# A wide attention loop: maxima in halves over three banks, loads on ACT's queue, the inverse root on POOL, both heads' sums in one operation

## The edit

1. The two matmuls of a maxima unit go to separate banks of three; each is waited for and given back alone. DVE reduces twice 128x512 instead of once 128x1024, and one more small operation per half group joins the partial maxima. The third bank is that of the row sums.
2. The loads of the next groups leave SP and are issued by ACT, one at a time on even steps, behind that step's exponentials.
3. The inverse root goes to POOL, as 18 operations (`slopes`).
4. DVE adds both heads' exponentials in one operation over 128x1024, POOL adds none. It waits for both exponentials. The row sums become a glue unit, `sums`.
5. The tables `JOINT` and `NORM` run a step later in places, and DVE's order in a step becomes: answers, maxima, addition, then the rest of the glue.
6. The last chunk's glue, which runs after the last step, gets buffers of its own (`final`) and starts a step earlier (`LAG`).

```diff
-        LAG = 8
+        MB = 3
+        LAG = 7
...
-        m1 = k.sb("m1", [P, CPB, HP * NT])
+        m1 = k.sb("m1", [P, CPB, 2, HP * NT])
...
-        pm = k.ps("pm", [P, 2, CH])
+        pm = k.ps("pm", [P, MB, CH])
         pg = k.ps("pg", [P, 2, CH])
-        pacc, pden = k.ps("pacc", [P, CH]), k.ps("pden", [P, CH])
+        pacc = k.ps("pacc", [P, CH])
...
-        JOINT = dict(wide=(1, 1), narrow=(2, 2), mix=(4, 5), query=(8, 9, 10, 11), value=(12, 13, 14, 15))
-        NORM = dict(wide=(1, 1), mix=(5, 6), out=(9, 10, 11, 12), turn=(15, 16), query=(19, 20))
+        JOINT = dict(wide=(2, 2), narrow=(3, 3), mix=(5, 6), query=(9, 10, 11, 12), value=(13, 14, 15, 16))
+        NORM = dict(wide=(2, 2), mix=(5, 6), out=(9, 10, 11, 12), turn=(16, 17), query=(19, 20))
         work = {}
         for c in range(NCH):
             for kind, plan in (("joint", JOINT), ("norm", NORM)):
                 for what, steps in plan.items():
                     for n, s in enumerate(steps):
                         work.setdefault(begin(kind, c) + s, []).append((kind, what, c, n))
+        for x in range(BLOCKS):
+            work.setdefault(KC * (x + 1) + 1, []).insert(0, ("attend", "sums", x, 0))
         END = max(work) + 4
...
+        spare_v, spare_p = vs[:, 1:3].rearrange("p s c n -> p s (c n)"), probs[:].rearrange("p r h n -> p (r h n)")
+        usual = Buffers(c64[:], a[:], cna[:], cnb[:], za[:], zb[:], v64[:], x1[:], ab[:])
+        final = Buffers(spare_v[:, 0].rearrange("p (k n) -> p k n", k=KH), spare_v[:, 1].rearrange("p (k n) -> p k n", k=KH),
+                        *split(qs0[:, 2]), *split(ks0[:, 2]),
+                        spare_p[:, 0:NT * H].rearrange("p (t h) -> p t h", t=NT), spare_p[:, NT * H:2 * NT * H].rearrange("p (t h) -> p t h", t=NT),
+                        spare_p[:, 4 * CH:8 * CH].rearrange("p (r a n) -> p r a n", r=ABR, a=2))
+        def buffers(kind, c):
+            return final if (kind, c) == ("norm", NCH - 1) else usual
...
+        def load0(eng, G, n):
+            m, g = source(G)
+            dst, name, r, part = ((qs0, "q", 0, 0), (ks0, "k", 0, 0), (qs0, "q", 1, 0), (ks0, "k", 1, 1))[n]
+            eng.dma_start(dst[r * BHD:(r + 1) * BHD, G % SLOT].bitcast(F32),
+                          scr[m + name][part, g * P:(g + 1) * P].rearrange("(j d) n -> d j n", j=HP)).then_inc(loaded0[G % SLOT], 16)
+        def load1(eng, G, n):
+            m, g = source(G)
+            dst, name, part = ((qs1, "q", 1), (ks1, "k", 0))[n]
+            eng.dma_start(dst[0:BHD, G % 2].bitcast(F32),
+                          scr[m + name][part, g * P:(g + 1) * P].rearrange("(j d) n -> d j n", j=HP)).then_inc(loaded1[G % 2], 16)
+        def loadv(eng, G):
+            m, g = source(G)
+            b, pair = divmod(g, NP)
+            eng.dma_start(vs[:, G % SLOT], scr[m + "v"][b * S:(b + 1) * S, pair * P:(pair + 1) * P]
+                          .rearrange("(c p) n -> p c n", p=P)).then_inc(loadedv[G % SLOT], 16)
...
-                sp.wait_ge(den_out, x + 1)
+                sp.wait_ge(pg_free, past("attend", "sums", x, 0))
...
+                if u is final:
+                    sp.wait_ge(pv_done, STEPS)
+                elif number(kind, c):
                     earlier = before(kind, c)
                     sp.wait_ge(pg_ready, past(earlier[0], "mix", earlier[1], KH - 1))
                     sp.wait_ge(zb_done, KH * number(kind, c))
-                sp.dma_start(c64[:], scr[m + "out"][b * H:(b + 1) * H, tok].rearrange("(c p) n -> p c n", p=P)).then_inc(c_in, 16)
+                sp.dma_start(u.c64, scr[m + "out"][b * H:(b + 1) * H, tok].rearrange("(c p) n -> p c n", p=P))\
+                    .then_inc(c_last if u is final else c_in, 16)
...
-                    if G + 1 < NGR:
-
-                        sp.wait_ge(pv_done, NSTEP * G)
-                        if G > 0:
-                            load1(G + 1)
-                    if G + 2 < NGR:
-                        load0(G + 2)
-                        loadv(G + 2)
...
-        def add_up(eng, j, s):
+        def add_up(dve, s):
 
             x, kc = divmod(s, KC)
             if kc == 0:
                 return
-            eng.wait_ge(exp_done, HP * s + j + 1)
+            dve.wait_ge(exp_done, HP * s + HP)
             if kc == 1:
                 if x >= CPB:
 
-                    eng.wait_ge(den_ready, x - 1)
-                earlier = probs[:, (s - 1) % RING, j]
+                    dve.wait_ge(pg_ready, past("attend", "sums", x - CPB, 0))
+                earlier = probs[:, (s - 1) % RING]
             else:
-                eng.wait_ge(sum_done[j], (KC - 1) * x + kc - 1)
-                earlier = sums[:, x % CPB, j]
-            eng.tensor_tensor(sums[:, x % CPB, j], earlier, probs[:, s % RING, j], ALU.add).then_inc(sum_done[j], 1)
+                dve.wait_ge(sum_done, (KC - 1) * x + kc - 1)
+                earlier = sums[:, x % CPB]
+            dve.tensor_tensor(sums[:, x % CPB], earlier, probs[:, s % RING], ALU.add).then_inc(sum_done, 1)
...
+            def slopes(c):
+                pool.wait_ge(mv_done, NT * c + NT)
+                if c:
+                    pool.wait_ge(x1_done, NT * c)
+                link(pool.tensor_scalar(ve[:], mv[:, :, 1], EPS, None, ALU.add))
+                link(pool.tensor_scalar(rstd[:].bitcast(I32), ve[:].bitcast(I32), -0.5, float(0x5f3759df), ALU.mult, ALU.add))
+                for _ in range(4):
+                    link(pool.tensor_tensor(half[:], rstd[:], rstd[:], ALU.mult))
+                    link(pool.tensor_tensor(half[:], half[:], ve[:], ALU.mult))
+                    link(pool.tensor_scalar(half[:], half[:], -0.5, 1.5, ALU.mult, ALU.add))
+                    link(pool.tensor_tensor(rstd[:], rstd[:], half[:], ALU.mult))
+                pool.sem_inc(rstd_done, 1)
...
-                if x < STEPS:
-                    add_up(pool, 1, x)
...
+                    if what == "out" and n == NT - 1:
+                        slopes(c)
...
-                N = NM * G + n
                 slot = G % SLOT
                 if n == 0:
                     pe.wait_ge(loaded0[slot], 16 * MAX_LOADS * (G // SLOT + 1))
-                early = N < HALF
-                if N >= 2:
-
-                    pe.wait_ge(mx_done, N - 1 if early else N)
-                dst = pg if early and n % 2 else pm
                 q0 = (hq * NT + i) * P
                 for kh in range(2):
-                    last = pe.matmul(dst[:, kh], qs0[:, slot, j, q0:q0 + P], ks0[:, slot, j, kh * CH:(kh + 1) * CH],
-                                     start=True, stop=True)
-                last.then_inc(mx_ready, 1)
+                    part = 2 * (NM * G + n) + kh
+                    if part >= MB:
+                        pe.wait_ge(mx_done, part - MB + 1)
+                    pe.matmul(pm[:, part % MB], qs0[:, slot, j, q0:q0 + P], ks0[:, slot, j, kh * CH:(kh + 1) * CH],
+                              start=True, stop=True).then_inc(mx_ready, 1)
...
-                    if t % PB == 0:
-                        row_sums(t // PB - 1)
...
+                if what == "sums":
+                    pe.wait_ge(sum_done, (KC - 1) * (c + 1))
+                    for j in range(HP):
+                        last = pe.matmul(dst[j * ONES:(j + 1) * ONES], ones[:], sums[:, c % CPB, j], start=True, stop=True)
+                    last.then_inc(pg_ready, 1)
...
+                    G, s = divmod(x, NSTEP)
+                    if G and s == 2:
+                        act.wait_ge(pv_done, NSTEP * G)
+                    if G and s in (2, 4) and G + 1 < NGR:
+                        load1(act, G + 1, s // 2 - 1)
+                    if G and G + 2 < NGR:
+                        if s == 6:
+                            needs(act, G + 2)
+                        if s in (6, 8, 10, 12):
+                            load0(act, G + 2, s // 2 - 3)
+                        if s == 14:
+                            loadv(act, G + 2)
...
-                N = NM * G + n
-                dve.wait_ge(mx_ready, N + 1)
                 col = j * NT + i
-                src = pg if N < HALF and n % 2 else pm
-                dve.tensor_reduce(m1[:, hq, col:col + 1], src[:], AX.XY, ALU.max).then_inc(mx_done, 1)
+                for kh in range(2):
+                    part = 2 * (NM * G + n) + kh
+                    dve.wait_ge(mx_ready, part + 1)
+                    dve.tensor_reduce(m1[:, hq, kh, col:col + 1], pm[:, part % MB], AX.X, ALU.max).then_inc(mx_done, 1)
                 if n % HALF == HALF - 1:
                     finish(G, hq)
 
             def finish(G, hq):
 
-                dve.wait_ge(mx_done, NM * G + (hq + 1) * HALF)
-                dve.tensor_scalar(mneg[:, 0:HP * NT], m1[:, hq], -1.0, None, ALU.mult).then_inc(m_chain, 1)
...
+                if what == "sums":
+                    if c >= CPB:
+                        dve.wait_ge(ev_out[c % CPB], 48 * (c // CPB))
```

(29 more changed lines are left out.)

198 lines of the change are left out of this document (93 added, 105 removed).

## What the kernel has to compute

```python
ctx = einsum('bhqk,bhkd->bhqd', softmax(scores), v)        # 16 narrow heads of 16 columns
causal_ctx = _mha(hidden_states, hidden_states, ca_Win, ca_bin, ca_Wout, ca_bout, CAUSAL_HEADS)   # 4 wide heads of 64
ctx = ctx * (1.0 - CAUSAL_W) + causal_ctx * CAUSAL_W
meta_ctx = _mha(ctx, ctx, mc_Win, mc_bin, mc_Wout, mc_bout, META_HEADS)                          # 4 wide heads again
ctx = ctx * (1.0 - META_W) + meta_ctx * META_W
```

## Baseline

| | us |
|---|---|
| median of 3 runs | 3381.54 |
| lowest and highest run | 3378.05, 3386.22 |
| the profiled execution's own time | 3380.14 |
| its span (first to last instruction) | 3378.4 |
| the wide stage within it | 1079 to 2159 |
| PE busy, whole span | 2825.8 (84%) |
| DVE busy, whole span | 2089.8 (62%) |
| ACT busy, whole span | 1393.7 (41%) |

### One profiled run, no edit

One profiled execution on the slowest core, in us unless ns is written; L12 is line 12 of the kernel. 1 busy time (PEld: TensorE's weight loads), 2 busy tenths in 40 slices (PEclk: granted clock), 3 DMA queues, 4 the chain that ended last, 5 costly groups with the idle time before them and its releaser, 6 DMA issues. The chain is left out here.

```text
span 3378.4 us, 45606 instructions
## 1 busy us (share of the span) xinstructions
PE 2825.8 (84%) x14080; PEld 1816.8 (54%) x14081; DVE 2089.8 (62%) x2906; ACT 1393.7 (41%) x2432; POOL 966.4 (29%) x834
## 2 busy tenths in 40 slices
PE   7959999999997799989988887568886552999996
PEld 6835445455452345555544544455664431888886
DVE  5558777777772677767768885454554750433346
ACT  2306666666665243433433433223343210233335
...
GB/s 234 304 232 279 274 163 60 55 73 59 59 45 53 97 139 128 139 139 128 140 137 105 136 91 86 115 97 85 88 89 75 92 92 99 52 87 131 160 94 131
DMA packets 243971, 409.04 MB, mean 121 GB/s; under 512 B 38687, under 2 KB 139143, under 8 KB 242503
## 3 DMA queue, kind: packets, MB, share of 16 engines
...
## 5 line engine op out<-in xcount | busy, mean ns | idle before, releaser
L623 DVE TENSOR_REDUCE an_m<-an_psm 128x1 f32<-128x1024 f32 x512 | 604.7, 1220 | 190.6 <-PE an_psm L547 189.2
L603 ACT ACTIVATE an_probs<-an_pst 128x512 f32<-128x512 f32 x1024 | 533.2, 605 | 257.4 <-PE an_pst L574 257.0
L1315 ACT ACTIVATE wj_probs<-wj_pst 128x512 f32<-128x512 f32 x512 | 298.9, 596 | 453.0 <-PE wj_pst L1171 452.0
L1062 POOL TENSOR_TENSOR wj_sums<-wj_sums,wj_probs 128x512 f32<-128x512 f32 x192 | 282.2, 1470 | 417.0 <-ACT wj_probs L1315 416.6
L547 PE MATMUL an_psm<-an_ks,an_qs 127*128 127x512 f32 x1024 | 368.0, 444 | 38.4 <-DMA an_vs<-scr_v 30.9
L1329 DVE TENSOR_REDUCE wj_m<-wj_pm 128x1 f32<-128x1024 f32 x252 | 307.0, 1218 | 76.4 <-PE wj_pm L1135 74.4
L574 PE MATMUL an_pst<-an_qs,an_ks 128*128 128x512 f32 x1024 | 338.2, 408 | 10.5 <-issue 6.0
L547 PEld LDWEIGHTS an_psm<-an_ks,an_qs 127*128 127x128 f32 x1024 | 180.1, 198 | 273.5 <-issue 207.3
L559 PE MATMUL an_pacc<-an_probs,an_vs 128*32 128x512 f32 x2048 | 273.7, 606 | 11.3 <-ACT an_probs L603 11.0
L574 PEld LDWEIGHTS an_pst<-an_qs,an_ks 128*128 128x128 f32 x1024 | 193.4, 190 | 121.9 <-ACT an_probs L603 69.3
L1150 PE MATMUL wj_pacc<-wj_probs,wj_vs 128*64 128x512 f32 x1024 | 258.6, 628 | 0.0
...
...
## 6 DMA issues: line engine op xcount, KB each, us to landing
...
```

Of the source, the lines that this page charges most:

```text
L603: act.activation(probs[:, s % 2, j], pst[:, (GH * s + j) % RING], ACT.Exp, scale=HD ** -0.5).then_inc(exp_done, 1)
L623: dve.tensor_reduce(m1[:, hq, col:col + 1], psm[:, n % 2], AX.XY, ALU.max).then_inc(mx_done, 1)
L1062: eng.tensor_tensor(sums[:, x % CPB, j], earlier, probs[:, s % RING, j], ALU.add).then_inc(sum_done[j], 1)
L1315: act.activation(probs[:, x % RING, j], pst[:, j], ACT.Exp, scale=BHD ** -0.5).then_inc(exp_done, 1)
```

## Timing with the edit

The edit saved 2.3% of the run time.

| | before | after |
|---|---|---|
| median of 8 runs, us | 3383.79 | 3306.22 |
| lowest and highest | 3378.05, 3393.34 | 3296.58, 3313.59 |
| profiled execution's span | 3378.4 | 3308.9 |
| ratio, 95% interval | | 0.9767, 0.975 to 0.9784 |

The account below looks back on a forecast made before the run. PE was taken as nearest limit, DVE not far behind. Gains of 52 (joint), 20 (norm), 5.4, 4, 3 (groups 10, 1, 0) and 6 (tail), less 1, made 89 us: 3380.14 to 3291 profiled, median 3292; range 3250 to 3362.

Parts of the forecast that it names:

- PE bounds, DVE follows: Whole loop: PE is the nearest limit, DVE not far behind; after the change a joint group needs PE 54.2, DVE 52.5 us.
- DVE paces: Rival, in the loop: DVE's added work sets the length, joint and norm groups end at 60, about 3348 us; chance 0.17.
- the wait for the second head's exponential: Rival (slower), at DVE's joint addition: it waits about 0.94 us, next reductions behind it, 36 us slower, 3417; chance 0.06.
- DVE's 52.5 in the sum: DVE's need in a joint group: 46.8 + 1.3 for halved reductions + 0.4 for joining maxima + 4.0 for additions, in us.
- The rule of the Trainium skill beside the rival: Set beside the rival that DVE limits the loop: moving work off saturated DVE may make sense, though POOL shares its port.
- The halves: Maxima over three banks: PE's 0.5 us loss per pair of steps goes, 4.0 per joint and plain group, 3.5 per norm group.
- The store's wait: Joint groups: ACT's 6.7 us wait for a query's store goes as SP drops the loads, 4.3 us gained per joint group.
- The tables and DVE's order "cost nothing by themselves": Glue a step later and DVE's new order within a step: no cost, each answer still has the step after its unit.
- The inverse root "is hidden in the groups": Norm groups: 3.83 us leave DVE, POOL's chain takes about 4.7 (3.9 to 7), hidden; PE gains 6.0 per norm group.
- The tail: After the last step: own buffers remove PE's 6.14 us wait, POOL's chain costs 1 to 3; 6 us off, 0 to 12.
- a joint gain: Joint groups: from 62.5 to 56 us, a gain of 6.5 each, 52 us over eight groups.
- a norm gain: Norm groups: from 61.0 to 56 us, a gain of 5 each, 20 us over four groups.

## Review

### Why the prediction was right, and where it wasn't

- **PE bounds, DVE follows.** Right: 53.7 and 48.8 of 55.0 in a joint group. Neither "DVE paces" nor the wait for the second head's exponential came about (DVE's waits for exponentials are 19.3 us in 21 places, 12 more than before). DVE's 52.5 in the sum was too high: in group 8 the additions took 2.4 us more, not 4.0, as one head's had taken 1.05 there on average, from 0.67 to 1.83 and not 0.94; and two small operations that had taken 0.97 before now take 0.18 and 0.17. DVE and POOL lengthened each other's short operations: POOL's 0.2 us operation took 1.12 beside DVE's addition, and DVE's 0.17 us operation 2.31 beside POOL's. The rule of the Trainium skill beside the rival (page "Perfetto Trace Analysis", section "Optimizing Scalar/DVE Operations"), that a move between DVE and POOL might not help since they share a port, agrees with this, and with the run that put the inverse root back on DVE (stage 983.3 for 983.4); that the port is the reason no run here shows.
- **The halves.** Right in the plain groups (a pair of group 1 from 5.5 to 4.9 us) and at the start. Mis-sized elsewhere: "4.0 us per joint and plain group, and 3.5 in a norm group" was group 1's loss carried to groups whose glue already hid it. The run with one reduction shows 1.0 in a joint group; in a norm group steps 2 to 8 take 23.2 us together before and after, and steps 10 to 14 have the same lengths, 2.1, 4.2, 2.1, 3.3 and 1.5.
- **The store's wait.** Right that it goes, and its size of 4.3 us fits group 8 before, with 2.3 of idle time and some 1.7 lost at the lower clock behind it; wrong in the cause, "SP no longer issues 7 x 0.61 us of loads". With the loads back on SP it stays away, with the row sums later it returns. The loads' cost on ACT was nothing, as taken.
- **The tables and DVE's order "cost nothing by themselves".** They gave. The joint table a step later is worth 2.0 us a joint group, and 0.5 and 0.9 us of PE's waits for `cnb` and `zb` left group 8. Of the 7.9 us of a joint group on average the parts do not add up exactly: with the old table and the store's wait put back the group is still 4 us shorter than before. DVE's new order within a step was not undone in any run, so its share is not shown.
- **The inverse root "is hidden in the groups".** The step that failed most. Its 6.9 us lay within the bound of 3.9 to 7, at its upper end: a link took 0.28 us and not 0.26, and DVE's additions lengthened two operations by 1.9 in all, which was not foreseen. Its consumer stood too near, behind DVE's other work: it moved the stall from the last step of a group (10.7 before in group 12, 3.4 now) into the first two of the next (7.4, now 11.9), 2.8 us gained in all where 6.0 were forecast. Group 15, taken as unchanged, is 7.5 longer, 5.3 of it in its first two steps.
- **Left out altogether:** POOL's addition of the residual's bias, which now meets DVE's small operations on the maxima. It made step 9 longer by 3.5 us in three groups and by 0.7 in group 13, whose step 9 had taken 9.3 already. The run that takes it off POOL shortens groups 11 to 14 by 15.1 us. The moved loads have a part in it: with them back on SP the residual lands later and three groups of four escape.
- **The tail** gave 3.3 of the 6. The wait of 6.14 us for the scaling rows is gone, as forecast. Against it the three waits at the transposition, 15.0 us in all before (3.09, 5.49, 6.41), came to 19.7 (3.09, 10.41, 6.20), 4.7 where the chain on POOL was to cost 1 to 3.

That the time fell into the range with a forecast of 89 us was in part luck: a joint gain that was too small by 11, group 0's by 3 and group 10's by 2 stood against a norm gain, with group 15, that was too large by 29.
